# Seven ScalarE chunks in the last group, first ids loaded alone, fills in one go, late weights issued from SP

## The chip, the cores and the metric

One core of one Trainium2 chip. The metric is the device time of one execution in microseconds; the median of three runs is compared. A profiled execution, taken apart, gives the trace.

## What is computed

A recommendation tower over 1024 examples: 39 embedding rows of 16 numbers per example are gathered, three compressed-interaction (CIN) layers follow, and then a small network.

```
def _cin_layer(X0, Xi, W, b):                     # H = 128, F0 = 39, D = 16
    Wr = W.reshape(H, F0_, Fi)
    return jnp.einsum('hjk,bjd,bkd->bhd', Wr, X0, Xi) + b[None, :, None]
X0 = embedded_features                            # (1024, 39, 16), gathered by ids
Xi = X0
for W, b in Ws:                                   # three layers: W0, W1, W2
    Xi = _cin_layer(X0, Xi, W, b)
    res.append(Xi.sum(axis=2))
h = jnp.concatenate([concat(res), dense_ctx], axis=1)
h = jnp.maximum(h @ W_top1 + b_top1, 0.0)
h = jnp.maximum(h @ W_top2 + b_top2, 0.0)
y = h @ W_top3
```

## The kernel before

The batch is cut into 8 tiles of 128 examples, a tile into 16 groups of 8 examples (128 rows of example and dimension). Five engines run hand-ordered lists of instructions, held together by semaphores; nothing is planned at run time, and each engine works in order.

Gathers. `gather` (L433) fetches 128 embedding rows into `emb` with an indirect DMA from GpSimd's queue. There are 320 of them, in units: the first four units are half quarters of 16 examples with 5 gathers each, later units are quarters of 32 examples with 10. GpSimd issues the first 23 (`AHEAD`) as soon as VectorE has added table bases to ids (L748), and the rest between its additions, 4 or 3 or 2 in a group (`GATHERS`, L125). SP writes each landed unit to a DRAM buffer `turned` (L311), reads it back turned as `x_f` (L317), and then as 18 rotated copies `x_lay` (L326). For the first two units the rotated copies are not read from DRAM: TensorE makes them from `x_f` by matmuls with the constant `spread` (`first_fill`, L803), six fills that ScalarE and VectorE copy out of PSUM (`first_copy`, L329).

Layer 0. VectorE multiplies rotated copies into `z` (`products`, L650), one call a group; TensorE turns a pair of groups into `cin0` by 7 matmuls (`layer0`, L812), fourteen records in the trace since a plain f32 matmul leaves two. ScalarE and VectorE split the result into `x1_hi` and `x1_lo`.

Layer 1. For each group TensorE multiplies `x1` with W1 (`three_passes`, L825) in ten chunks of four j (the last has three): five chunks for ScalarE (banks `y_act`) and five for VectorE (banks `y_dve`), in the order of `ORDER` (L100). ScalarE scales its chunks into `scaled` (L489), GpSimd adds them up in `parts` (L444), four additions a group, and then VectorE multiplies and adds its own five chunks onto the same `parts` (`multiply_add`, L690), one instruction for a j, and reduces (`x2_sum`, L706). VectorE's chunks of a group are worked off while TensorE does the next group. Two groups later TensorE makes `G` (`g_matmul`, L856), which ScalarE copies into `g_sb`; G needs `x_diag`, loaded by SP (`load_diagonal`, L389).

Layer 2 and the top. After 16 groups, `layer2` (L866) multiplies `g_sb` with W2, and three small layers follow. For tiles 0 to 6 this runs among the first groups of the next tile, for the last tile alone at the end (L1002 to L1014).

The start. SP issues all small loads (L349 to L358) and ScalarE the four loads of W1 (L619). TensorE waits for six constants (L983), then runs `WARM_TO - WARM_FROM` steps of four matmuls on the identity, each step behind one more issued gather (L985 to L988), then three fills, layer 0 of the first pair, the other three fills, and the tiles. In group 3 ScalarE issues the loads of W2 and the top weights (`load_late`, L598). In the first tile VectorE takes the products 4 to 11 at places of their own (`PRODUCTS_FIRST`, `PRODUCTS_LATER`, L116 and L117): a number of the first list comes behind the first chunk of a group, one of the second at the end of the group.

Of the kernel before, what the change touches and what calls it, by code (L numbers as in the profile page):

```python
# [29 lines left out]
P = 128  # L30
B, F, D, H = 1024, 39, 16, 128
# [62 lines left out]
GQ = UNITS[-1].gathers  # L94
NDENSE, N1, N2 = 16, 512, 256
# [20 lines left out]
PRODUCTS_FIRST = {2: 5, 4: 7, 6: 9, 7: 11}  # L116
PRODUCTS_LATER = {1: 4, 3: 6, 5: 8, 6: 10}  # L117
# [5 lines left out]
WARM_FROM, WARM_TO, WARM_STEP = 3, 15, 4  # L123
AHEAD = 23
GATHERS = [4, 3] + [3, 2] * (TILES * GPT // 2 - 1)  # L125
# [21 lines left out]
def dve_j(m):  # L147

    return range(JC * (AC + m), min(JC * (AC + m) + JC, F))
# [17 lines left out]
def dlrm_cin_kernel(nc, tables, ids, bases, dense_t, w0a, w0b, b0, w1_t, b1, w2_t, b2,  # L167
                    wt1, bt1, wt2, bt2, wt3, identity, spreads, row_mask, turned, out):
    ctx = ExitStack()
    with ctx:  # L170
# [69 lines left out]
        first_banks = [y_dve[2], y_dve[0], y_dve[1], g_ps, y_dve[2], y_dve[0]]  # L240

        s_ids = sem("ids_loaded")
        s_rows = sem("rows_added")
# [104 lines left out]
        def _(sp):  # L348
            sp.dma_start(ids_sb[:, :], ids).then_inc(s_ids, 16)  # L349
            sp.dma_start(bases_sb[:, :], bases).then_inc(s_ids, 16)  # L350
# [7 lines left out]
            sp.dma_start(parts[:, B1, :], bass.AP(b1.tensor, 0, [[0, P], [1, H]])).then_inc(s_const, 16)  # L358

# [46 lines left out]

            def body(t, first, last):
# [24 lines left out]
        def _(pool):  # L432
            def gather(n):  # L433

                q = n // GQ
                if n % GQ == 0 and q >= RING:
                    pool.wait_ge(s_turned, turns_done(q - RING))
# [11 lines left out]
            def body(t, first, last):  # L449
                for i in range(GPT):  # L450
# [3 lines left out]
                    for m in range(1, AC):  # L454
# [17 lines left out]
        def _(act):  # L472
# [91 lines left out]
            def body(t, first, last):  # L564
                for i in range(GPT):
# [32 lines left out]
            def load_late():  # L598

                act.dma_start(w2[:, :, :], w2_t).then_inc(s_w2, 16)  # L600
                act.dma_start(wt1_z[:, :, :], wt1[0:3 * H, :].rearrange("(l p) n -> p l n", p=P)).then_inc(s_top, 16)
                act.dma_start(wt2_sb[:, :, :], wt2.rearrange("(l p) n -> p l n", p=P)).then_inc(s_top, 16)
                act.dma_start(wt3_sb[:, :], wt3).then_inc(s_top, 16)
                act.dma_start(bt1_sb[:, :], bt1).then_inc(s_top, 16)
                act.dma_start(bt2_sb[:, :], bt2).then_inc(s_top, 16)
                act.wait_ge(s_pad, 2)
                act.dma_start(wt1_dense[0:NDENSE, :], wt1[3 * H:3 * H + NDENSE, :]).then_inc(s_top, 16)

# [40 lines left out]
        def _(dve):  # L649
# [40 lines left out]
            def multiply_add(t, i, m):  # L690

                wait(dve, s_ydve, t, GPT * DC, DC * i + m + 1)
                if m == 0:
# [3 lines left out]
                    wait(dve, s_pool, t, GPT * POOL_STEPS, POOL_STEPS * (i + 1))  # L697
                bank = y_dve[DVE_BANK[m]]
                for k, j in enumerate(dve_j(m)):
# [6 lines left out]
            def x2_sum(t, i):  # L706

                wait(dve, s_steps, t, GPT * STEPS, STEPS * (i + 1))
# [5 lines left out]
            def body(t, first, last):  # L714
                for i in range(GPT):
# [3 lines left out]
                    if first and i < 2 * ZLEAD:  # L719
# [27 lines left out]
            dve.wait_ge(s_ids, 32)  # L747
# [333 lines left out]
```

## Time and profile before

| what | us |
|---|---|
| median of 3 runs | 1348.38 (1347.62 to 1351.68) |
| profiled execution | 1353.15 |
| its span, first to last instruction | 1351.1 |
| TensorE busy in the span | 1307.2 (97%) |
| VectorE busy | 1077.1 (80%) |
| GpSimd busy | 1048.8 (78%) |
| ScalarE busy | 856.6 (63%) |
| mean granted clock of TensorE | 0.989 |

A granted clock of 1.00 is 2.4 GHz and 0.50 is 1.2 GHz. Busy times count instructions between their start and end, so an engine that is 97% busy may still run part of it at half clock. Shares over the whole span hide the stages: the kernel has a start of some tens of microseconds, a long uniform middle, and an end of about 25 us behind the last group.

### The profile page before, as it was taken

How to read it: one execution, taken by the hardware profiler on the slowest of the kernel's cores; microseconds unless marked ns; L12 is line 12 of the kernel's file. 1: busy time of each engine (PE TensorE's matmuls, PEld its weight loads, DVE VectorE, ACT ScalarE, POOL GpSimd, SP SyncE). 2: the span in 40 equal slices, each digit the busy share in tenths (PEclk: the TensorE clock that was granted, in tenths of full speed). 3: DMA queues.
4: the chain of work that ended last, by engine and by line, in shares of the span. 5: the costliest groups of instructions: out<-in, count | busy, mean ns of one | idle time of the engine just before them, and what ended most of it. 6: DMA issues, size and time to landing. Idle time of an engine off the chain costs nothing.

```text
span 1351.1 us, 22904 instructions
## 1 busy us (share of the span) xinstructions
PE 1307.2 (97%) x6280; PEld 1077.0 (80%) x6280; DVE 1077.1 (80%) x2846; ACT 856.6 (63%) x2873; POOL 1048.8 (78%) x836
## 2 busy tenths in 40 slices
PE   4868999999999999999999999999999999999998
PEld 4656888888888787888888888887888878888887
DVE  2756999589977999688996899868996789968884
ACT  1534777477756677567775677657775677756773
POOL 5656899589976899678996799868997789967662
PEclk9878999999999999999999999999999999999999
DMA  5251022222211222202222111222222022220100
GB/s 136 51 169 48 13 51 55 54 53 51 46 36 35 55 54 55 53 5 53 54 55 54 46 37 37 51 50 54 55 53 53 6 55 55 55 54 18 40 1 1
DMA packets 132485, 66.01 MB, mean 49 GB/s; under 512 B 100911, under 2 KB 108793, under 8 KB 132229
## 3 DMA queue, kind: packets, MB, share of 16 engines
q1 hardware_dynamic: 119477, 55.42, 16.2%
q0 software_dynamic: 10240, 2.64, 2.6%
q10 hardware_dynamic: 2640, 6.49, 1.4%
q8 instruction: 50, 0.82, 0.2%
q14 instruction: 78, 0.64, 0.2%
HBM read 57.78 MB, written 4.13 MB: 46 GB/s over the span
## 4 chain that ended last, share of the span: by engine, by line
PE 92%; DVE 3%; issue 1%; POOL 1%; DMA 1%; ACTq 1%; ACT 1%; SPq 0%; DVEq 0%; POOLq 0%
PE y_act L829 32%; PE y_dve L829 30%; PE cin L820 14%; PE misc L874 5%; PE g_ps L863 5%; DVE parts L703 2%; PE misc L886 1%; PE y_dve L988 1%; POOL parts L447 1%; PE misc L896 1%; DVE z L665 1%; PE misc L799 1%; DMA parts<-in_b 1%; DVE w_lo L744 1%; PE misc L888 0%
## 5 line engine op out<-in xcount | busy, mean ns | idle before, releaser
L497 ACT ACTIVATE scaled<-y_act,x_bd 128x128 f32<-128x128 f32 x2560 | 723.4, 373 | 426.7 <-PE y_act L829 400.5
L703 DVE SCALAR_TENSOR_TENSOR parts<-y_dve,x_bd,parts 128x128 f32<-128x128 f32 x2432 | 668.8, 340 | 218.4 <-PE y_dve L829 217.3
L447 POOL TENSOR_TENSOR parts<-parts,scaled 128x512 f32<-128x512 f32 x384 | 571.9, 1489 | 123.4 <-ACT scaled L497 103.5
L438 POOL DMA_INDIRECT emb<-in_tables,rows x320 | 308.8, 965 | 61.9 <-POOL parts L447 27.3
L829 PE MATMUL y_act<-w_hi,x_hi 128*128 128x512 f32 x640 | 325.4, 508 | 7.0 <-ACT scaled L497 7.0
L829 PE MATMUL y_dve<-w_hi,x_hi 128*128 128x512 f32 (+1 forms) x640 | 288.0, 450 | 1.9 <-DVE parts L703 1.9
L820 PE MATMUL cin<-z,w 117*128 117x256 f32 (+1 forms) x896 | 272.4, 387 | 13.5 <-DVE z L665 13.5
L829 PE MATMUL y_act<-w_hi,x_lo 128*128 128x512 f32 x640 | 253.0, 395 | 0.0
L829 PE MATMUL y_act<-w_lo,x_hi 128*128 128x512 f32 x640 | 251.9, 394 | 0.0
L829 PE MATMUL y_dve<-w_hi,x_lo 128*128 128x512 f32 (+1 forms) x640 | 245.4, 383 | 0.0
L829 PE MATMUL y_dve<-w_lo,x_hi 128*128 128x512 f32 (+1 forms) x640 | 244.7, 382 | 0.0
L447 POOL TENSOR_TENSOR parts<-scaled 128x512 f32<-128x512 f32 x128 | 167.8, 1311 | 92.3 <-issue 48.0
L820 PEld LDWEIGHTS cin<-z,w 117*128 117x128 f32 (+1 forms) x896 | 172.5, 194 | 49.2 <-DVE z L665 11.9
L665 DVE TENSOR_TENSOR z<-x_lay 117x1024 f32<-117x1024 f32 x128 | 208.0, 1626 | 1.6 <-ACT x_lay L334 1.6
L711 DVE TENSOR_REDUCE x<-parts 128x128 f32<-128x640 f32 x128 | 166.7, 1303 | 4.4
L829 PEld LDWEIGHTS y_act<-w_hi,x_hi 128*128 128x128 f32 x640 | 120.8, 189 | 41.5 <-ACT scaled L497 15.2
L829 PEld LDWEIGHTS y_dve<-w_hi,x_hi 128*128 128x128 f32 x640 | 120.9, 189 | 36.0 <-DVE parts L703 14.7
L829 PEld LDWEIGHTS y_act<-w_hi,x_lo 128*128 128x128 f32 x640 | 120.8, 189 | 27.3
L829 PEld LDWEIGHTS y_act<-w_lo,x_hi 128*128 128x128 f32 x640 | 121.7, 190 | 21.7 <-issue 0.6
L829 PEld LDWEIGHTS y_dve<-w_lo,x_hi 128*128 128x128 f32 x640 | 121.5, 190 | 21.7
L829 PEld LDWEIGHTS y_dve<-w_hi,x_lo 128*128 128x128 f32 x640 | 120.7, 189 | 21.7
L486 ACT COPY g_sb<-g_ps 128x320 f32<-128x320 f32 x128 | 96.4, 753 | 8.9 <-PE g_ps L863 8.9
(71 smaller groups left out, 620.7 us busy)
## 6 DMA issues: line engine op xcount, KB each, us to landing
x_lay<-turned SPq DMA_DIRECT2D x540, 78.0 KB
emb<-in_tables,rows POOLq DMA_INDIRECT x320, 2.5
x_diag<-x_bd SPq DMA_DIRECT2D x256, 9.8 KB
w<-in_w_t ACTq DMA_DIRECT2D x1, 2496.0 KB, 11.2
x_f<-turned SPq DMA_DIRECT2D x30, 78.0 KB
turned<-emb SPq DMA_DIRECT2D x30, 72.0 KB
g_sb<-in_w_t ACTq DMA_DIRECT2D x3, 640.0 KB, 7.8
turned<-emb SPq DMA_DIRECT2D x30, 48.0 KB
```

The lines of the kernel that those rows point to most:

```text
L438: nc.gpsimd.indirect_dma_start(out=emb[:, q % RING, n % GQ * D:(n % GQ + 1) * D], out_offset=None, in_=tables, in_offset=bass.IndirectOffs ...
L447: nc.gpsimd.tensor_tensor(out_, a, b, ALU.add).then_inc(s_pool, 1)
L486: nc.scalar.copy(g_sb[:, :, GB * i:GB * i + GB].rearrange("k j b -> k b j"), g_ps[:, 0:GB * FJ].rearrange("k (b j) -> k b j", b=GB)).then_ ...
L497: ins = nc.scalar.activation(to[:, k * H:(k + 1) * H], y_act[(AC * i + m) % ACT_BANKS][:, k * H:(k + 1) * H], ACT.Copy, scale=x_bd[:, i, j ...
L665: nc.vector.tensor_tensor(to.rearrange("r (m n) c -> r m n c", m=NA), lay[:, 0:NA, :].unsqueeze(2).broadcast_to([KR, NA, NB, P]), lay[:, N ...
L703: nc.vector.scalar_tensor_tensor(out=acc, in0=bank[:, k * H:(k + 1) * H], scalar=x_bd[:, i, j:j + 1], in1=acc, op0=ALU.mult, op1=ALU.add). ...
L711: nc.vector.tensor_reduce(x2[:, i % 2, :], parts[:, first:first + JC + 1, :].rearrange("p s h -> p h s"), AX_X, ALU.add).then_inc(s_x2, 1)
L744: nc.vector.tensor_tensor(w1_lo[:, cols], w1_raw[:, cols], w1_hi[:, cols].bitcast(F32), ALU.subtract).then_inc(s_w1lo, 1)
L820: ins = nc.tensor.matmul(cin0, w0[0:rows, k, :], z[0:rows, pair % 2, k, :], start=(k == 0), stop=(k == KT - 1))
L829: ins = nc.tensor.matmul(bank[:, 0:hi - lo], x[:, i % 4 * P:(i % 4 + 1) * P], w[:, lo:hi], start=(p == 0), stop=(p == 2))
L863: nc.tensor.matmul(g_ps[:, 0:GB * FJ], x2[:, i % 2, :], x_diag[:, q % 2, i % QG, :, :], start=True, stop=True).then_inc(s_g, 1)
L874: ins = nc.tensor.matmul(misc[:, 0:P], w2[:, j, :], g_sb[:, j, :], start=(j == 0), stop=(j == F - 1))
```

## The change

In the start:

- SP loads only the first 20 columns of ids and bases (the first four units, `FIRST_GATHERS`), then the six constants, and behind them W0 and the other 300 columns. VectorE adds bases in two parts; GpSimd waits for the second part ahead of gather 20. ScalarE issues its W1 loads only when the first ids have landed.
- The warm matmuls wait for gathers 4 to 10 (7 steps of 4) in place of 3 to 14 (12 steps of 4). The six fills run back to back, three for each half as `x_f` lands, into banks of their own, then 10 more warm matmuls, then layer 0. What waited for the first-half copies between the fills is gone; all copies are waited for ahead of the tiles.
- `PRODUCTS_FIRST` and `PRODUCTS_LATER` put the products 4 to 7 in groups 1 to 3, and from group 4 on the normal place (`i + ZLEAD`) holds.
- `AHEAD` is 24 and the first two groups issue 3 gathers each; after group 1 thirty are issued, as before.
- `load_late` is issued by SP, in tile 0 behind `lay_out(t, 3)`, and no longer by ScalarE.

In the end: the last group has seven chunks for ScalarE and three for VectorE (`LAST_ORDER`), so six additions on GpSimd and 11 steps on VectorE; G of group 14 comes behind all VectorE chunks of group 15; eight plain matmuls on the identity (`WARM_LAST`) stand ahead of the last G.

```
+LAST_AC, LAST_DC = 7, 3
+LAST_ORDER = [("act", 0), ("act", 1), ("dve", 0), ("act", 2), ("dve", 1), ("act", 3), ("dve", 2), ("act", 4),
+              ("dve", 3), ("act", 5), ("dve", 4), ("act", 6)]
+WARM_LAST = 8
-PRODUCTS_FIRST = {2: 5, 4: 7, 6: 9, 7: 11}
-PRODUCTS_LATER = {1: 4, 3: 6, 5: 8, 6: 10}
+PRODUCTS_FIRST = {1: 4, 3: 7}
+PRODUCTS_LATER = {1: 5, 2: 6}
-WARM_FROM, WARM_TO, WARM_STEP = 3, 15, 4
-AHEAD = 23
-GATHERS = [4, 3] + [3, 2] * (TILES * GPT // 2 - 1)
+WARM_FROM, WARM_TO, WARM_STEP, WARM_MORE = 4, 11, 4, 10
+AHEAD = 24
+GATHERS = [3, 3] + [3, 2] * (TILES * GPT // 2 - 1)
...
-        first_banks = [y_dve[2], y_dve[0], y_dve[1], g_ps, y_dve[2], y_dve[0]]
+        first_banks = [y_dve[2], y_dve[0], y_dve[1], g_ps, y_act[1], y_act[0]]
...
+            def load_ids(gs, loaded):
+
+                sp.dma_start(ids_sb[:, gs], ids[:, gs]).then_inc(loaded, 16)
+                sp.dma_start(bases_sb[:, gs], bases[:, gs]).then_inc(loaded, 16)
+
+            load_ids(slice(0, FIRST_GATHERS), s_ids_first)
             sp.dma_start(ident[:, :], identity).then_inc(s_const, 16)
-            sp.dma_start(w0_two[:, 0], w0a).then_inc(s_w0, 16)
-            sp.dma_start(w0_two[:, 1], w0b).then_inc(s_w0, 16)
-            sp.dma_start(spread, spreads).then_inc(s_const, 16)
...
+            sp.dma_start(spread, spreads).then_inc(s_const, 16)
+            sp.dma_start(w0_two[:, 0], w0a).then_inc(s_w0, 16)
+            sp.dma_start(w0_two[:, 1], w0b).then_inc(s_w0, 16)
+            load_ids(slice(FIRST_GATHERS, ALL_GATHERS), s_ids)
...
                 lay_out(t, 3)
+                if first:
+                    load_late()
...
+                if n == FIRST_GATHERS:
+                    pool.wait_ge(s_rows, 2)
...
-                    for m in range(1, AC):
+                    for m in range(1, act_chunks(t, i)):
...
-                    if first and i == 3:
-                        load_late()
-                    for m in range(AC):
+                    for m in range(act_chunks(t, i)):
...
+            act.wait_ge(s_ids_first, 32)
             for n in range(W1_LOADS):
...
-                    if first and i < 2 * ZLEAD:
+                    if first and i < ZLEAD:
...
-            pe.wait_ge(s_xf_first[0], 16)
-            for m in range(FILLS // 2):
-                first_fill(m)
+            for half in range(2):
+                pe.wait_ge(s_xf_first[half], 16)
+                for m in range(half * FILLS // 2, (half + 1) * FILLS // 2):
+                    first_fill(m)
+            for k in range(WARM_MORE):
+                nc.tensor.matmul(misc[:, 0:P], ident[:, :], ident[:, :], start=True, stop=True)
             pe.wait_ge(s_w0sum, 1)
             for k in range(KT):
                 layer0(0, 0, k)
             x_two_waits(0, 0)
             x_stage_two(0, 0)
-            pe.wait_ge(s_first_act, 1)
-            pe.wait_ge(s_first_dve, 1)
-            for m in range(FILLS // 2, FILLS):
-                first_fill(m)
+            pe.wait_ge(s_first_act, 4)
+            pe.wait_ge(s_first_dve, 2)
             tiles(pe, body)
             t, early = TILES - 1, N1 // P - 1
-            for m in range(DC):
+            for m in range(LAST_DC):
                 dve_chunk(t, GPT - 1, m)
-                if m == 1:
-                    g_matmul(t, GPT - 2)
+            g_matmul(t, GPT - 2)
             last_top1(t, range(early), 0)
+            wait(pe, s_y, t, 1, 0)
+            wait(pe, s_xbd, t, QUARTERS, QUARTERS)
+            for k in range(WARM_LAST):
+                nc.tensor.matmul(misc[:, 0:P], ident[:, :], ident[:, :], start=True, stop=True)
             g_matmul(t, GPT - 1)
```

## Rows read from the trace of the kernel before

**Rows 1.** windows by stage: busy us (count) per engine, TensorE clock, DMA share

```profile
0.00:45.72 45.72, 25.84 (x138) 22.51 (x138) 12.44 (x24) 8.47 (x10) 23.64 (x27) 0.93 0.47 121
45.72:71.99 26.27, 19.70 (x81) 14.49 (x81) 25.48 (x44) 15.73 (x55) 21.42 (x17) 0.97 0.16 32
71.99:147.22 75.23, 63.79 (x239) 49.79 (x238) 46.29 (x127) 37.87 (x130) 46.53 (x39) 0.85 0.36 99
147.22:219.42 72.20, 72.20 (x321) 58.54 (x320) 65.80 (x177) 51.83 (x176) 66.32 (x53) 1.00 0.22 51
...
36.34:42.65 6.31, 6.31 (x15) 4.58 (x16) 1.53 (x5) 0.00 (x0) 2.04 (x2) 0.50 0.42 84
```

**Rows 2.** waits of PE, 70 to 148 us: total us, times, longest us

```profile
PE cin L820 <- DVE z L665: 10.3, 3, 5.2
PE y_act L829 <- ACT scaled L497: 6.3, 1, 6.3
```

**Rows 3.** timeline, first 30 us, SP, VectorE, GpSimd: start, us, queue or engine, line

```profile
1.23 0.42 SPq L350 DMA_DIRECT2D bases_sb<-in_bases  x1
...
7.76 0.49 DVE L748 CUSTOM_DVE_ANT_0 rows<-ids_sb,bases_sb 128x640 uint16<-128x640 uint16 x1 [7.76 <-DMA bases_sb<-in_bases]
...
8.54 1.09 POOL L438 DMA_INDIRECT emb<-in_tables,rows  x1 [8.09 <-DVE rows L748]
...
17.20 0.39 SPq L311 DMA_DIRECT2D turned<-emb  x1
...
19.46 0.34 SPq L317 DMA_DIRECT2D x_f<-turned  x1
...
22.76 1.39 SPq L311 DMA_DIRECT2D turned<-emb  x3
```

**Rows 4.** tile view, us to landing: gather issued at 8.54, at 14.93, x_f reads

```profile
DMA to landing us min/median/max: 6.5/6.5/6.5
...
DMA to landing us min/median/max: 2.4/2.4/2.4
...
DMA to landing us min/median/max: 1.8/1.8/1.8
```

**Rows 5.** timeline, TensorE: warm matmuls, fills, layer 0, first chunk for ScalarE

```profile
16.72 13.68 PE L988 MATMUL y_dve<-ident 128*128 128x128 f32 x96 [16.72 <-DMA parts<-in_b]
...
30.33 2.85 PE L808 MATMUL y_dve<-x_f,scaled 60*117 60x256 f32 x12
...
36.34 6.31 PE L820 MATMUL cin<-z,w 117*128 117x256 f32 x14 [3.16 <-DVE z L665]
...
45.72 0.50 PE L829 MATMUL y_act<-w_hi,x_hi 128*128 128x512 f32 x1
```

**Rows 6.** groups of instructions, 45 to 72 us: VectorE's w1_low and products

```profile
L744 DVE TENSOR_TENSOR w_lo<-g_sb,w_hi 128x256 fp32r<-128x256 f32 x10 | 9.8, 1053 | 0.0
...
L665 DVE TENSOR_TENSOR z<-x_lay 117x1024 f32<-117x1024 f32 x4 | 6.9, 1741 | 0.8 <-ACT x_lay L334 0.8
```

**Rows 7.** timeline, 60 to 90 us: GpSimd, SP, ScalarE

```profile
66.78 1.76 POOL L438 DMA_INDIRECT emb<-in_tables,rows  x1 [0.16 <-POOL parts L447]
...
73.38 8.57 SPq L326 DMA_DIRECT2D x_lay<-turned  x18
...
88.20 2.17 ACT L497 ACTIVATE scaled<-y_act,x_bd 128x128 f32<-128x128 f32 x8 [9.00 <-issue]
```

**Rows 8.** timeline of the end: GpSimd, ScalarE, VectorE, TensorE

```profile
1322.45 4.16 POOL L447 TENSOR_TENSOR parts<-parts,scaled 128x512 f32<-128x512 f32 x3 [0.44 <-POOL parts L447]
...
1324.05 1.18 ACT L497 ACTIVATE scaled<-y_act,x_bd 128x128 f32<-128x128 f32 x4
...
1327.72 5.00 DVE L703 SCALAR_TENSOR_TENSOR parts<-y_dve,x_bd,parts 128x128 f32<-128x128 f32 x19
...
1334.04 0.81 PE L863 MATMUL g_ps<-x_diag,x 128*128 128x320 f32 x2 [1.98 <-DVE x L711]
...
1335.64 8.97 PE L874 MATMUL misc<-g_sb,w 128*128 128x128 f32 x78 [0.34 <-ACT g_sb L486]
```

More of the change, by code:

```diff
@@ L94 @@
 GQ = UNITS[-1].gathers
+FIRST_GATHERS = UNITS[FIRST_UNITS].first
 NDENSE, N1, N2 = 16, 512, 256
@@ L107 @@
 POOL_STEPS = AC - 1
+LAST_STEPS = F - LAST_AC * JC
 B1 = JC
@@ L144, in act_j, with is_last, act_chunks, dve_chunks @@
     return range(JC * m, JC * m + JC)
-def dve_j(m):
-    return range(JC * (AC + m), min(JC * (AC + m) + JC, F))
+def is_last(t, i):
+    return t == TILES - 1 and i == GPT - 1
+def act_chunks(t, i):
+    return LAST_AC if is_last(t, i) else AC
+def dve_chunks(t, i):
+    return LAST_DC if is_last(t, i) else DC
+def dve_j(t, i, m):
+    first = JC * (act_chunks(t, i) + m)
+    return range(first, min(first + JC, F))
 def w1_js(n, parts):
@@ L405, in load_dense, with load_late @@
                 sp.dma_start(dense[0:NDENSE, :], dense_t[:, t * P:(t + 1) * P]).then_inc(s_dense, 16)
+            def load_late():
+                sp.dma_start(w2[:, :, :], w2_t).then_inc(s_w2, 16)
+                sp.dma_start(wt1_z[:, :, :], wt1[0:3 * H, :].rearrange("(l p) n -> p l n", p=P)).then_inc(s_top, 16)
+                sp.dma_start(wt2_sb[:, :, :], wt2.rearrange("(l p) n -> p l n", p=P)).then_inc(s_top, 16)
+                sp.dma_start(wt3_sb[:, :], wt3).then_inc(s_top, 16)
+                sp.dma_start(bt1_sb[:, :], bt1).then_inc(s_top, 16)
+                sp.dma_start(bt2_sb[:, :], bt2).then_inc(s_top, 16)
+                sp.wait_ge(s_pad, 2)
+                sp.dma_start(wt1_dense[0:NDENSE, :], wt1[3 * H:3 * H + NDENSE, :]).then_inc(s_top, 16)
             def body(t, first, last):
@@ L629, in _ @@
             w1_high(3)
+            for m in (3, 5):
+                act.wait_ge(s_spread, m + 1)
+                first_copy(nc.scalar.copy, m, s_first_act)
             act.wait_ge(s_const, 16 * 6)
@@ L695, in multiply_add @@
                         wait(dve, s_xbd, t, QUARTERS, i // QG + 1)
-                    wait(dve, s_pool, t, GPT * POOL_STEPS, POOL_STEPS * (i + 1))
+                    wait(dve, s_pool, t, GPT * POOL_STEPS, POOL_STEPS * i + act_chunks(t, i) - 1)
                 bank = y_dve[DVE_BANK[m]]
-                for k, j in enumerate(dve_j(m)):
+                for k, j in enumerate(dve_j(t, i, m)):
                     acc = slabs(i)[:, k, :]
@@ L706, in x2_sum @@
             def x2_sum(t, i):
-                wait(dve, s_steps, t, GPT * STEPS, STEPS * (i + 1))
+                wait(dve, s_steps, t, GPT * STEPS, STEPS * i + (LAST_STEPS if is_last(t, i) else STEPS))
                 wait(dve, s_g, t, GPT, i - 1)
@@ L745, in w1_low, with add_bases @@
                                         ALU.subtract).then_inc(s_w1lo, 1)
-            dve.wait_ge(s_ids, 32)
-            nc.vector.tensor_tensor(rows[:, :], ids_sb[:, :], bases_sb[:, :], ALU.add).then_inc(s_rows, 1)
+            def add_bases(gs):
+                nc.vector.tensor_tensor(rows[:, gs], ids_sb[:, gs], bases_sb[:, gs], ALU.add).then_inc(s_rows, 1)
+            dve.wait_ge(s_ids_first, 32)
+            add_bases(slice(0, FIRST_GATHERS))
             nc.vector.memset(wt1_dense[:, :], 0.0).then_inc(s_pad, 1)
@@ L947, in body @@
                     before = (t, i - 1) if i > 0 else None if first else (t - 1, GPT - 1)
-                    for c, (to, m) in enumerate(ORDER):
+                    for c, (to, m) in enumerate(LAST_ORDER if is_last(t, i) else ORDER):
                         if c == 6:
```

33 lines of the change are left out of this document (10 added, 23 removed).

## The prediction

> **What bounds the kernel now.** I read it by stages first, with the windows view [rows 1]; its bounds are starts of matmuls: 45.72 us is the first chunk of group 0, 71.99 the G matmul in group 2, 147.22 that in group 8, 219.42 that in group 0 of the second tile. In the last of these stretches TensorE is busy without a gap at a granted clock of 1.00 (2.4 GHz), while VectorE is busy 65.80 of 72.20 us. So the middle is bound by TensorE, at 72.20 / 8 = 9.03 us a group, and nothing that the change does touches it. What can be won lies ahead of 147.22 and behind the last group. Six groups at 9.03 us would take 54.2 us; from 71.99 to 147.22 they take 75.23, so 21.1 us are lost there. The waits view [rows 2] says why: three waits for products in z, 10.3 us with the longest 5.2 (that one ends at 71 us, before this stretch), and one of 6.3 us for ScalarE. That leaves 5.1 + 6.3 = 11.4 us idle, which is 75.23 - 63.79 [rows 1]. The other 9.7 us are TensorE at half clock behind each gap (mean 0.85).
>
> Then the start in order of time. Ids land and are added at 7.76, the first gather starts at 8.54, unit 0's rows can be written back at 17.20, unit 1's at 22.76 [rows 3]. TensorE runs its 96 warm records from 16.72 without a pause to 30.4, and only then the fills [rows 5], though the x_f that they read was asked for at 19.46 [rows 3] and needs 1.8 us [rows 4]. So until 30.4 the warm matmuls are the bound, not the data. Behind the fills TensorE waits 3.16 us for z and then runs layer 0 at a clock of 0.50 (1.2 GHz), 6.31 us [rows 1, 5]. Last the end: GpSimd's additions, VectorE's 19 steps and its reduction, G, then layer 2 [rows 8].
>
> **First ids alone.** The issue of bases started at 1.23 [rows 3]. Two transfers of 20 columns with nothing in front should land as an x_f read does, 1.8 us after issue [rows 4], so at about 3.1; with the add and the step to GpSimd (8.54 - 7.76 = 0.78 at most) the first gather starts at about 3.6, 4.9 us earlier. Unit 1 then lands at 22.76 - 4.9 = 17.9. Unit 0 does not gain as much. A gather issued at 8.54, with the loads of W1 and W0 in flight, took 6.5 us to land, one at 14.93 took 2.4 [rows 4]. In the changed kernel W1 waits for ids, so the same bytes are in flight from about 4 to 15 us and lie over all of unit 0's gathers. I take unit 0 to land when they end, at about 16.5; the bounds are 11 (2.4 us each, no hindrance) and 17.2 (no gain).
>
> The Trainium skill (DMA: Bandwidth & Descriptors, Queues, rings and completion order) says that each DMA engine serves the queues that have work for it in turn, one packet at a time. By that rule unit 0 would not be held up by the bulk, and the time would be the rival "nothing holds unit 0" below; the 6.5 us row speaks against it.
>
> The second part of ids and the wait for it ahead of gather 20 cost nothing while that part lands before gather 20 is due, at about 3.6 + 20 x 1.3 = 30 us (ten gathers took (22.76 - 2.4 - 8.54) / 9 = 1.3 each; before, the last of SP's loads had landed at 16.72 [rows 5]). W1 later by about 3 us is hidden: W1 is first needed by chunks behind layer 0.
>
> **Warm matmuls, fills, layer 0.** Seven steps are 56 records; the last step waits for gather 10, issued by about 22.76 - 2.4 - 4.9 = 15.5 and done 1 us later, so they end near 17.4. x_f of unit 0 comes at 16.5 + (19.46 - 17.20) + 1.8 = 20.6. TensorE is idle for 3.2 us, as long as the 3.16 us behind which it ran at 0.50 [rows 5, 1]. So I take the first three fills at half clock: 2 x 2.85 = 5.7, to 26.3; x_f of unit 1 has come by about 24. The second three take 2.85 at full clock, to 29.1. Twenty warm records at 8.97 / 78 = 0.115 [rows 8] take 2.3, to 31.4; meanwhile z is made from the first half. Layer 0 at full clock takes 6.31 / 2 = 3.15 and ends at 34.6; before it was 36.34 + 6.31 = 42.65. That is 8.1 us. Before, the chunks started at 45.72, 3.07 later, because half of the fills stood between; now x1 alone does, which I estimate at 1.15 from the same gap less 2 us of fills. So chunks start at 35.7, 10.0 us earlier.
>
> **Group 0 to the G of group 2.** This took 26.27 us, of which 19.70 busy [rows 1]. VectorE is the bound: ten pieces of w1_low cost it 9.8 us [rows 6] ahead of its first chunk, and that stays. Products 4 and 5 now both come within group 1's work, so product 5 no longer stands behind one more chunk of 4 steps (4 x 5.00 / 19 = 1.05) [rows 8]; the gap of TensorE shortens and with it the half clock behind it (about 0.6), and products at their mean of 1.74 [rows 6] in place of the slow ones save about 1. I take 2.7 off, 23.6 us; the bounds are 0 and 6.6 (all idle time gone). G comes at 35.7 + 23.6 = 59.3, 12.7 us earlier.
>
> **Groups 2 to 8.** The products 6 to 11 are a group earlier, so the two later waits for z go. load_late leaves ScalarE's queue, where its issues cost 9.00 us in which ScalarE did nothing [rows 7] and TensorE waited 6.3. With the gaps the half clock goes. I take the whole 21.1 us. What is late next: product 8 in group 4 needs the lays of the fifth unit. The last gather of that unit started at 66.78 and the last lay was issued by 81.95 [rows 7], so with landing 17 us pass; from the end of group 1 on VectorE to the product lie two groups and a chunk, 20 us by 9.03. The cover is 3 us. The 24th gather ahead is 1.3 us on GpSimd, idle there.
>
> On SP, late weights hold what is queued behind them: the load of dense, the diagonal of quarter 2, the first lay_out of tile 1. By the same 15 us of gathers and lays, SP is free 1.7 groups after group 5, the weights hold it one group more (9.00), the diagonal takes under another, and its G comes in group 10, so some 8 us are left. It costs nothing.
>
> **The end.** GpSimd's three last additions end at 1322.45 + 4.16 = 1326.61, 1.39 each; ScalarE's fifth chunk ends at 1325.23 [rows 8]. Two more chunks of 1.18 are done at 1327.6, two more additions at 1329.4. VectorE, which started its last 19 steps at 1327.72, starts 1.7 later, but makes 11 steps: 8 x 5.00 / 19 = 2.1 fewer. Gain 0.4; bounds -0.7 (additions slowed) and +1. The eight plain matmuls are 16 records, 1.84 us, inside a wait of 1.98 [rows 8]. The clock over the whole end is 1.00 already as far as the records tell, so I give them nothing; without the cover they would cost up to 1.84.
>
> **The sum.** 12.7 + 21.1 + 0.4 = 34.2 us off the profiled span of 1351.1, 1317 in that execution, whose own time was 1353.15, 2.05 above its span. The median of the runs shown is 1348.38, 4.8 below the profiled one; the same saving gives 1348.4 - 34.2 = **1314**.
>
> **The rivals.**
> - *Nothing holds unit 0* (or its clock stays up). The first fills follow the warm matmuls without a gap, to 20.3, the second three stand behind unit 1's x_f at about 23, layer 0 ends at 31.3. That saves 3.3 more: 1311. Against it is the 6.5 us landing; for it that the bulk may end sooner. With VectorE's wait gone as well (another 3.9) 1307. Chance 0.25 together.
> - *A new wait takes the place of the old one.* If lays miss the 3 us of cover, or VectorE is still behind in groups 2 to 4, TensorE stops again and pays half clock. Half of the 21.1 us comes back: 1324. For it: VectorE was busy 25.48 of 26.27 us in groups 0 to 2 [rows 1]. Against it: 46.29 of 75.23 later. Chance 0.22.
> - *Little in groups 0 to 2 and at the start*: unit 0 at 17.2 and later, all fills and layer 0 slow. Another 6 us back: 1320. Chance 0.1.
> - *Slower than before*: late weights clog SP. Its diagonals and lays stand behind them, and TensorE stops in group 10 and in the next tile. The cover is some 8 us; to be slower by 4 us the hold would have to last 8 + 34 + 4 = 46 us, five times the 9.00 that ScalarE paid. Chance 0.02.
> - *The last group doesn't do what it is arranged for*: 0.7 us worse in place of 0.4 better, 1315; too little to tell.
>
> **How the numbers follow.** Forecast 0.41; the rivals as given. The range takes in the optimistic start (1307) and the half-lost gain of groups 2 to 8 (1324). A measurement of this kernel tells about 0.3%, 4 us, from no change: faster by more 0.96, within 0.02, slower 0.02.
>
> **What would show it.** First gather near 3.6; unit 0's write-back on SP at 16 to 17, unit 1's by 19.5; layer 0 ending at 31 to 35, its records at 3.15 us in all; the G of group 2 at 59, that of group 8 at 59 + 54 = 113 with no wait for z above 1 us and ScalarE's "issue" gap gone; VectorE's last chunk starting 1.7 us later against the end of TensorE's work, with 11 steps. I am wrong if the stretch from the G of group 2 to that of group 8 takes more than 58 us, or if the first gather starts after 5.

## The result and the profile after

| | before | after |
|---|---|---|
| median, us | 1349.24 (1347.62 to 1351.68) | 1327.70 (1326.99 to 1328.58) |
| ratio, 95% interval | | 0.9839 (0.9822 to 0.9856) |
| profiled execution, its span | 1353.15, 1351.1 | 1326.99, 1325.2 |

The change saves 21.5 us where 34.2 were forecast, and 1327.7 lies outside the range of 1306 to 1324. By places of the profiled executions:

| us | before | forecast | after |
|---|---|---|---|
| first gather | 8.54 | 3.6 | 3.69 |
| unit 0's x_f asked for | 19.46 | 18.8 | 21.40 |
| first chunk for ScalarE | 45.72 | 35.7 | 40.47 |
| G of group 2 | 71.99 | 59.3 | 64.78 |
| G of group 8 | 147.22 | 113 | 119.82 |
| last G but two to last G | 12.93 | 12.5 | 12.74 |
| last G to the end | 17.06 | 17.06 | 18.58 |

Executions of one kernel differ in how long TensorE's clock is low in the first 40 us and behind the last G, and a trace shows one of them, so the mean granted clock of the others is given below where it decides.

The windows view of the kernel after, with the same bounds as [rows 1] and then finer ones at the start (columns as there; the last but two is TensorE's granted clock, 1.00 being 2.4 GHz and 0.50 being 1.2):

```profile
0.00:40.47 40.47, 25.37 (x118) 21.77 (x119) 12.52 (x26) 8.90 (x11) 24.83 (x28) 0.87 0.55 136
40.47:64.78 24.31, 20.41 (x80) 15.49 (x81) 16.72 (x40) 15.23 (x54) 19.67 (x14) 0.93 0.16 32
64.78:119.82 55.04, 54.22 (x240) 43.73 (x238) 49.71 (x133) 38.00 (x130) 50.56 (x41) 1.00 0.37 102
119.82:192.00 72.18, 72.18 (x321) 58.58 (x320) 65.75 (x177) 51.80 (x176) 66.35 (x53) 1.00 0.30 78
...
24.00:26.00 2.00, 2.00 (x8) 1.52 (x7) 0.22 (x1) 0.58 (x1) 1.39 (x3) 0.65 0.22 34
26.00:34.00 8.00, 8.00 (x23) 5.92 (x22) 5.20 (x9) 3.97 (x5) 6.47 (x6) 0.50 0.44 82
34.00:36.00 2.00, 2.00 (x16) 2.00 (x16) 0.00 (x0) 0.00 (x0) 1.02 (x2) 0.79 0.44 98
```

Groups 2 to 8 now run like the middle: 54.22 us busy of 55.04 at full clock, against 63.79 of 75.23 at 0.85. The middle itself is unchanged. What is missing lies ahead of 40 us, where TensorE ran at half clock from about 24 to 35 us. The timeline of the kernel after, GpSimd and SP, answers to [rows 3]:

```profile
3.69 1.09 POOL L481 DMA_INDIRECT emb<-in_tables,rows  x1 [3.24 <-DVE rows L780]
...
16.14 0.38 SPq L334 DMA_DIRECT2D turned<-emb  x1
21.40 0.35 SPq L340 DMA_DIRECT2D x_f<-turned  x1
21.79 1.40 SPq L334 DMA_DIRECT2D turned<-emb  x3
24.76 0.34 SPq L340 DMA_DIRECT2D x_f<-turned  x1
```

The first gather is 4.85 us earlier and unit 0's rows can be written back 1.06 earlier, but the write takes 5.26 us (16.14 to 21.40) where it took 2.26, so x_f comes 1.94 later than before. The loads of W1 stand beside it. They were issued about 2.5 us later than before, as they wait for the first ids, but landed 6 us later. Tile view, us from issue to landing: W1's four loads before (the last, issued at 2.1, took the longest), then the last load after, issued at 4.6:

```profile
DMA to landing us min/median/max: 4.8/7.1/10.9
...
DMA to landing us min/median/max: 14.4/14.4/14.4
```

So W1 was in at 13.0 before and at 19.0 after. TensorE, answering to [rows 5]:

```profile
12.25 9.14 PE L1023 MATMUL y_dve<-ident 128*128 128x128 f32 x56 [12.25 <-DMA scaled<-in_spreads]
23.25 4.19 PE L845 MATMUL y_dve<-x_f,scaled 60*117 60x256 f32 x12 [1.87 <-DMA x_f<-turned]
27.24 1.91 PE L845 MATMUL g_ps<-x_f,scaled 60*117 60x256 f32 x4
28.95 3.62 PE L845 MATMUL y_act<-x_f,scaled 60*117 60x256 f32 x8
32.49 3.60 PE L1029 MATMUL misc<-ident 128*128 128x128 f32 x20
35.93 3.19 PE L857 MATMUL cin<-z,w 117*128 117x256 f32 x14
```

Behind a wait of 1.87 us the clock falls, and most of the fills (the second three, 1.91 + 3.62, wholly) and half of the twenty warm records run at half of it. Layer 0 runs at full clock, as forecast (3.19 against 6.31). Then the low parts of W1 and what follows, VectorE (its first line answers to [rows 6]):

```profile
42.73 3.44 DVE L775 TENSOR_TENSOR w_lo<-g_sb,w_hi 128x256 fp32r<-128x256 f32 x10
53.73 1.13 DVE L734 SCALAR_TENSOR_TENSOR parts<-y_dve,x_bd,parts 128x128 f32<-128x128 f32 x4 [7.56 <-POOL parts L490]
```

GpSimd beside it:

```profile
43.77 3.53 POOL L490 TENSOR_TENSOR parts<-scaled 128x512 f32<-128x512 f32 x1 [8.45 <-ACT scaled L540]
47.45 1.28 POOL L490 TENSOR_TENSOR parts<-parts,scaled 128x512 f32<-128x512 f32 x1
```

The ten pieces cost VectorE 3.44 us, not 9.8, yet its first chunk waits 7.56 us for GpSimd. The end, TensorE, answering to [rows 8]:

```profile
1293.88 0.70 PE L898 MATMUL g_ps<-x_diag,x 128*128 128x320 f32 x2
...
1302.83 1.95 PE L1046 MATMUL misc<-ident 128*128 128x128 f32 x16
1306.62 0.81 PE L898 MATMUL g_ps<-x_diag,x 128*128 128x320 f32 x2 [1.84 <-DVE x L742]
...
1308.21 10.49 PE L909 MATMUL misc<-g_sb,w 128*128 128x128 f32 x78 [0.34 <-ACT g_sb L529]
```

Behind the last G the clock falls, so layer 2 takes 10.49 us for the 8.97 of [rows 8].

### The profile page after: what moved, and what is told of

Read it like the earlier page. It is cut to its first block, busy times and chain, and to the rows that moved or that the text cites. A ratio compares the mean times of both kernels' runs of the same rounds, so it can differ in the third digit from the quotient of the medians.

```text
span 1325.2 us, 22899 instructions
## 1 busy us (share of the span) xinstructions
PE 1300.6 (98%) x6276; PEld 1075.6 (81%) x6276; DVE 1070.2 (81%) x2839; ACT 859.0 (65%) x2881; POOL 1053.8 (80%) x838
## 4 chain that ended last, share of the span: by engine, by line
PE 92%; DVE 3%; POOL 2%; issue 2%; DMA 1%; ACT 1%; POOLq 0%; SPq 0%; DVEq 0%; ACTq 0%
PE y_act L866 32%; PE y_dve L866 30%; PE cin L857 14%; PE misc L909 5%; PE g_ps L898 5%; DVE parts L734 2%; POOL parts L490 2%; PE misc L921 1%; PE misc L931 1%; PE misc L836 1%; POOL emb L481 1%; DMA emb<-in_tables,rows 1%; PE misc L923 0%; ACT scaled L540 0%; DVE z L696 0%
## 5 line engine op out<-in xcount | busy, mean ns | idle before, releaser
L866 PE MATMUL y_dve<-w_hi,x_hi 128*128 128x512 f32 x638 | 285.9, 448 | 4.3 <-DVE parts L734 4.0
L857 PE MATMUL cin<-z,w 117*128 117x256 f32 (+1 forms) x896 | 266.0, 379 | 0.2 <-DVE z L696 0.2
L866 PE MATMUL y_dve<-w_hi,x_lo 128*128 128x512 f32 x638 | 244.0, 382 | 0.0
L866 PE MATMUL y_dve<-w_lo,x_hi 128*128 128x512 f32 x638 | 243.3, 381 | 0.0
L857 PEld LDWEIGHTS cin<-z,w 117*128 117x128 f32 (+1 forms) x896 | 168.9, 190 | 33.1 <-DVE z L696 0.7
L866 PEld LDWEIGHTS y_act<-w_lo,x_hi 128*128 128x128 f32 x642 | 121.9, 190 | 21.5
L866 PEld LDWEIGHTS y_dve<-w_lo,x_hi 128*128 128x128 f32 x638 | 120.8, 189 | 21.4
```

What stands on the lines that cost most here:

```text
L857: ins = nc.tensor.matmul(cin0, w0[0:rows, k, :], z[0:rows, pair % 2, k, :], start=(k == 0), stop=(k == KT - 1))
L866: ins = nc.tensor.matmul(bank[:, 0:hi - lo], x[:, i % 4 * P:(i % 4 + 1) * P], w[:, lo:hi], start=(p == 0), stop=(p == 2))
```

## The experiments

Ratios are to the kernel before, run on the same chip. "Chunks" is the start of the first chunk for ScalarE, "G2" and "G8" the G of group 2 and of group 8 in the profiled execution. Five of the kernels have one and the same start (after, late_on_act, old_products, old_end, warm_last_14), and their chunks stand at 40.47 to 42.43. So up to 2 us between two single traces ahead of the chunks tell nothing, and the trace of the kernel after is the earliest of the five.

| run | median us | ratio (95%) | chunks | G2 | G8 |
|---|---|---|---|---|---|
| after | 1327.70 | 0.9839 (0.9822 to 0.9856) | 40.47 | 64.78 | 119.82 |
| before_again | 1350.50 (one execution) | | 44.02 | 70.31 | 143.46 |
| middle_only | 1330.25 | 0.9850 (0.9833 to 0.9866) | 44.70 | 68.09 | 123.13 |
| old_products | 1336.35 | 0.9889 (0.9867 to 0.9910) | 42.43 | 69.62 | 130.49 |
| late_on_act | 1332.51 | 0.9868 (0.9851 to 0.9884) | 41.83 | 66.13 | 126.97 |
| warm_two_more | 1324.44 | 0.9820 (0.9801 to 0.9839) | 36.08 | 60.37 | 115.43 |
| w1_half_late | 1329.56 | 0.9847 (0.9831 to 0.9864) | 42.65 | 66.94 | 122.00 |
| half_late_warm | 1327.05 | 0.9830 (0.9813 to 0.9846) | 41.07 | 65.37 | 120.38 |
| w1_low_ahead | 1325.17 | 0.9804 (0.9767 to 0.9840) | 40.43 | 62.49 | 117.55 |
| warm_and_low | 1320.99 | 0.9778 (0.9762 to 0.9794) | 40.47 | 62.57 | 117.61 |
| w1_behind_both | 1319.18 | 0.9771 (0.9753 to 0.9789) | 33.83 | 55.92 | 111.00 |
| w1_behind_alone | 1318.49 | 0.9760 (0.9742 to 0.9778) | 32.73 | 56.95 | 111.98 |
| ids_together | 1320.82 | 0.9773 (0.9752 to 0.9793) | 40.27 | 64.58 | 119.62 |
| w1_at_once | 1321.17 | 0.9781 (0.9765 to 0.9798) | 41.48 | 65.79 | 120.83 |
| old_end | 1328.52 | 0.9836 (0.9820 to 0.9851) | 42.06 | 66.37 | 121.43 |
| warm_last_14 | 1328.11 | 0.9838 (0.9820 to 0.9856) | 41.94 | 66.72 | 120.89 |

**before_again.** The kernel before, unchanged.

> The kernel before, unchanged, profiled a second time. Theory A (the saving was overrated because the one profiled execution of before, 4.8 us above the median, had stalls of its own): the stretch from the G of group 2 to that of group 8 is about 71 us here, not 75.2, and the span about 1346. Theory B (the profiled execution is typical in its stages and only longer as a whole): that stretch is again 75 us.

Groups 2 to 8 took 73.15 us here (143.46 - 70.31), 2.1 less than the 75.23 from which the prediction took its 21.1, and G8 came 3.8 us earlier. That is between the two theories (71 and 75): some 2 us of that saving belonged to one execution. The end differed too: layer 2 took 10.10 us here and 8.97 in the first trace of the same kernel.

**middle_only.** The kernel before with the products' new places and the late weights on SP.

```diff
-PRODUCTS_FIRST = {2: 5, 4: 7, 6: 9, 7: 11}
-PRODUCTS_LATER = {1: 4, 3: 6, 5: 8, 6: 10}
+PRODUCTS_FIRST = {1: 4, 3: 7}
+PRODUCTS_LATER = {1: 5, 2: 6}
-                    if first and i < 2 * ZLEAD:
+                    if first and i < ZLEAD:
...
-                    if first and i == 3:
-                        load_late()
...
                 lay_out(t, 3)
+                if first:
+                    load_late()
```

> The kernel before with two parts of the change alone: the new places of products 4 to 11, and the late weights issued by SP. Theory A (the forecast's reading of groups 2 to 8): the waits for z and the 9 us issue gap go, from the G of group 2 to that of group 8 about 55 us in place of 73 to 75, 18 to 20 us off the time, nearly the whole saving of the change. Theory B (these parts only pay behind the new start): half of it or less.

20.2 us of saving (1350.46 - 1330.25): nearly the whole of the change, whose saving is 21.5. Start and end together add 1.3 by these two numbers, each against the kernel before on its own chip, and the two ratios' intervals overlap. Groups 2 to 8 take 55.04, as in the kernel after.

**old_products and late_on_act.** The changed kernel with one half of the middle undone in each: the old places of the products, or

```diff
-                if first:
-                    load_late()
...
+                    if first and i == 3:
+                        load_late()
```

with load_late's DMAs on ScalarE's queue again.

> Changed kernel with products 4 to 11 at their old places. Theory A: the waits for z come back in groups 2, 4 and 6 with slow matmuls behind each, 10 to 13 us more than the changed kernel. Theory B (the waits came from the late start of VectorE alone): 4 us or less.

> Changed kernel with the late weights back on ScalarE in group 3. Theory A: ScalarE's 9 us of issue come back, TensorE waits 6 us and runs slow behind it, 8 to 9 us more than the changed kernel. Theory B (the gap is hidden now that products come earlier): 3 us or less.

Waits of TensorE, 60 to 128 us, of old_products (total us, times, longest us):

```profile
PE cin L857 <- DVE z L696: 10.7, 3, 5.6
```

The same view of late_on_act:

```profile
PE y_act L866 <- ACT scaled L527: 4.0, 1, 4.0
```

The three waits for z and the one for ScalarE [rows 2] come back, each with its own edit. The groups 2 to 8 take 60.87 (130.49 - 69.62) and 60.84 (126.97 - 66.13) in place of 55.04, 5.8 more each, and old_products loses another 2.9 ahead of G2 (27.2 from its chunks in place of 24.3). With both gaps, as before, it is 18.1 (73.15 - 55.04): more than twice 5.8, so neither half alone has the saving. By the medians the two lose 8.7 and 4.8 us against the kernel after, each between what its two theories expected (10 to 13 or at most 4, and 8 to 9 or at most 3). In the kernel after no queue pays for the move: SP issues load_late from 113.38 to 121.03 and nothing behind it stalls TensorE.

**warm_two_more.** `WARM_TO` 11 to 13 in the changed kernel: 72 warm records in place of 56 ahead of the fills.

> Changed kernel with two more steps of warm matmuls (gathers 11 and 12), 16 records at 0.115 us, which fill the 1.87 us in which TensorE waited for the first x_f. Theory A (the half clock from 24.7 to 35 us comes from that gap): the 24 fill records and 20 warm records run at 2.4 GHz, chunks for ScalarE start about 4 us earlier (36 in place of 40.5), 4 us off the time. Theory B (the fills' data bound the start): 0.5 us or less.

TensorE of this run:

```profile
12.01 10.70 PE L1023 MATMUL y_dve<-ident 128*128 128x128 f32 x72 [12.01 <-DMA scaled<-in_spreads]
23.20 2.85 PE L845 MATMUL y_dve<-x_f,scaled 60*117 60x256 f32 x12 [0.48 <-DMA x_f<-turned]
...
31.54 3.19 PE L857 MATMUL cin<-z,w 117*128 117x256 f32 x14
```

x_f came as late as in the kernel after (asked for at 21.32), the fills started at the same time, and yet layer 0 starts 4.39 us earlier: with 0.48 us of wait in front the clock stays at 1.00, and that alone is worth 4.4 us at G2 between these two traces. Two of the four executions took 1322.8 us at a mean clock of 0.997, this one among them; the other two took 1326.08 and 1327.68 at 0.995 and 0.994, so by these clocks 16 more records don't cover the wait each time.

**w1_half_late and half_late_warm.** W1's third and fourth load issued behind unit 0's write-back; the second run has 72 warm records as well.

```diff
-            for n in range(W1_LOADS):
+            def w1_load(n):
...
+            w1_load(0)
+            w1_load(1)
...
                 write_turned(act, 0, which)
+            w1_load(2)
+            w1_load(3)
```

> Changed kernel, but the third and fourth load of W1 are issued behind unit 0's write-back on ScalarE's queue. Theory A (the write-back, 5.3 us in place of 2.3, stands behind W1 and W0 in flight): write-back to x_f request about 2.5 us, unit 0 on SP at 14 to 16, the first fill at 19 to 20 in place of 23.25, 3 to 4 us off. Theory B (the gathers themselves are the bound and the transfers only shift): first fill at 23, no change.

> Both edits: third and fourth W1 load behind the write-back, and two more warm steps. Theory A: fills start at 19 to 20 or as soon as the warm matmuls end, at 2.4 GHz throughout, chunks for ScalarE at 33 to 35, 5 to 7 us off. Theory B: no more than one edit alone.

SP of w1_half_late:

```profile
16.44 0.39 SPq L334 DMA_DIRECT2D turned<-emb  x1
19.15 0.35 SPq L340 DMA_DIRECT2D x_f<-turned  x1
19.54 1.40 SPq L334 DMA_DIRECT2D turned<-emb  x3
24.71 0.33 SPq L340 DMA_DIRECT2D x_f<-turned  x1
```

Unit 0's write takes 2.71 us, so 2.55 of the 3.00 us by which it was longer than before came from W1's bulk. But the bulk now stands beside unit 1, whose write takes 5.17 where it took 2.97. Two of unit 0's three writes are issued on ScalarE's queue, behind W1 itself; unit 1's three are all on SP's, so there it is the bulk of another queue that delays them. And x_f itself, asked for at 19.15, released the fills only at 23.77, behind a wait of 2.60 us (half_late_warm: 1.98, fills at 23.85); half clock followed in both. No gain: the wait moved.

**w1_low_ahead.** `W1_MIDDLE` 10 to 20: all low pieces of W1 ahead of products 2 and 3.

> Changed kernel with all pieces of w1_low made ahead of the first x1_low, in the 6.5 us in which VectorE waits there. Theory A (GpSimd's first addition of 3.5 us stands behind w1_low, and VectorE's first chunk waits 7.6 us for GpSimd): the first addition takes 1.3 us, VectorE's first chunk starts 2 us earlier, the G of group 2 comes 2 to 3 us earlier. Theory B (TensorE or ScalarE sets group 0): first addition short, the G of group 2 unmoved.

GpSimd of this run:

```profile
43.74 1.27 POOL L490 TENSOR_TENSOR parts<-scaled 128x512 f32<-128x512 f32 x1 [8.72 <-ACT scaled L540]
```

With VectorE's ten pieces out of its way the addition takes 1.27 us for 3.53, VectorE's first chunk starts at 51.43 for 53.73, and G2 is 2.29 earlier with the chunks where they were. The median doesn't tell it: the four executions lie between 1317.78 and 1327.76.

**warm_and_low.** Both edits together.

> The changed kernel with two more warm steps ahead of the fills (WARM_TO 13) and all pieces of w1_low ahead of products 2 and 3 (W1_MIDDLE 20). Each alone brought the G of group 2 forward, by 4.4 and 2.3 us. Theory A (one shortens the half-clock stretch, the other the wait of VectorE's first chunk for GpSimd; two places in a row): the G of group 2 at 64.8 - 6.7 = 58 us, that of group 8 at 113, the time near 1321. Theory B (with layer 0 earlier the low pieces themselves are late, so the second gain is gone): G of group 2 no earlier than 60.4, the time near 1324.

The median, 1320.99, is what the added gains would give. The trace shows the other case: x_f asked for at 21.20, a wait of 1.54 us ahead of the fills, half clock behind it, and G2 at 62.57, the gain of the low pieces alone. That execution took 1325.01 at a mean clock of 0.995; the other four, 1318.89 to 1321.34 at 0.999 and 1.000. By these clocks 72 records cover the late x_f in most executions only; the others weren't traced.

**w1_behind_both and w1_behind_alone.** W1's third and fourth load wait for the write-backs of both units; the first run has the two edits above too, the second nothing else.

```diff
...
             w1_high(1)
+            act.wait_ge(s_turned, 16 * TURNS * 2)
+            w1_load(2)
+            w1_load(3)
             for m in (0, 2):
```

> As the run before it, and the third and fourth load of W1 are issued only when both first units are written back. Theory A (what made the write-backs 5.3 us is the bulk of W1 beside them): unit 0 from its write to its x_f request 2.7 us as with half of W1 late, unit 1 now 2.7 us too in place of 5.2, so layer 0 starts near 31 or earlier and the G of group 2 comes near 57; the chunks must not stand for W1's second half, which lands at about 31. Theory B (the writes themselves are slow, or W1's second half is now late for VectorE's low pieces): unit 1 takes 5 us again, or its wait goes to the low pieces and the G of group 2 is at 60 or later.

> The changed kernel with one edit: the third and fourth load of W1 are issued when both first units are written back (warm matmuls and the order of w1_low as in the changed kernel). Theory A (the bulk beside the write-backs is the whole of the missed start): x_f requests at 17.2 and 20.8 us, no half clock behind the 56 warm records, layer 0 at 29 to 30 and chunks at 34 to 35, the G of group 2 at 58 to 59 (a w1_low order worth 2.3 us later than with all three edits), the time near 1321. Theory B (the 72 warm records or the order of w1_low carry it): half clock in the fills, chunks at 38 or later, the time 1324 or more.

Timeline of w1_behind_alone, SP:

```profile
15.12 0.39 SPq L334 DMA_DIRECT2D turned<-emb  x1
17.38 0.35 SPq L340 DMA_DIRECT2D x_f<-turned  x1
17.88 1.39 SPq L334 DMA_DIRECT2D turned<-emb  x3
20.77 0.34 SPq L340 DMA_DIRECT2D x_f<-turned  x1
```

And TensorE of the same run:

```profile
11.07 8.90 PE L1030 MATMUL y_dve<-ident 128*128 128x128 f32 x56 [11.07 <-DMA scaled<-in_spreads]
19.91 2.85 PE L852 MATMUL y_dve<-x_f,scaled 60*117 60x256 f32 x12
22.98 1.12 PE L852 MATMUL g_ps<-x_f,scaled 60*117 60x256 f32 x4 [0.23 <-DMA x_f<-turned]
...
28.09 3.19 PE L864 MATMUL cin<-z,w 117*128 117x256 f32 x14
```

With 56 warm records the write-back takes the 2.26 us of the kernel before, the fills follow without a wait, the clock stays at 1.00, and chunks start at 32.73 (forecast 35.7), G8 at 111.98 (forecast 113). The saving is 32.5 us (1350.98 - 1318.49), against 34.2 forecast for the change. So W1's second half is the whole of what the start missed against its forecast; the two other edits add nothing that the times tell (1319.18 against 1318.49). Both versions beat both kernels; the four executions of w1_behind_both lie within 1.6 us, those of w1_behind_alone within 4.8.

**ids_together and w1_at_once.** The first edit undone: in ids_together the ids come in one load and W1 isn't held; in w1_at_once only the hold is taken away.

```diff
-            act.wait_ge(s_ids_first, 32)
             for n in range(W1_LOADS):
```

> The changed kernel with the first edit undone: all ids in one load, one addition, W1 not held for them; SP's other new order, the fills in one go and the middle stay. Theory A (first ids alone brought unit 0 no earlier, because the loads of W1 that now follow the ids stand beside its write-back): first gather at 8.5 us as in the kernel before, yet the x_f request of unit 0 at 18.8 to 19.5 in place of 21.4 and that of unit 1 at 25 to 26 in place of 24.8; the fills wait between the two halves, the G of group 2 at 63 to 68, the time 1326 to 1331. Theory B (first ids alone is worth the 4.9 us by which the first gather comes earlier): the G of group 2 at 69 or later, the time 1332 or more.

> The changed kernel with W1 issued at the start, as in the kernel before, and the ids still in two loads. Theory A (holding W1 until the first ids have landed is what puts its second half beside unit 0's write-back; with the ids in one load and no hold W1 had landed by then and the time was 1320.8): x_f of unit 0 is asked for 2.3 to 2.9 us behind its write, at 17 to 19 us, the half clock in the fills is gone or rare, the time 1317 to 1322. Theory B (it is the split of the ids, whose second part and addition now stand elsewhere, and not the hold): the write-back of unit 0 still takes 5 us, chunks at 40, the time 1326 to 1329.

Both beat the kernel after by about 7 us, ids_together below anything that was expected of it. So first ids alone, with W1 held behind them, costs, and the hold is the half that does. But the way there isn't quite the expected one: x_f was asked for at 20.89 and 21.27, as late as in the kernel after, though the write-back of w1_at_once took 2.26 again (19.01 to 21.27), because without the hold W1 is in by 9.9, but the ids land later (first gather 7.49) and so do the spreads that the warm records wait for. TensorE of w1_at_once:

```profile
14.56 9.24 PE L1022 MATMUL y_dve<-ident 128*128 128x128 f32 x56 [14.56 <-DMA scaled<-in_spreads]
23.73 2.85 PE L844 MATMUL y_dve<-x_f,scaled 60*117 60x256 f32 x12
26.89 1.87 PE L844 MATMUL g_ps<-x_f,scaled 60*117 60x256 f32 x4 [0.32 <-DMA x_f<-turned]
```

The warm records end at 23.8 and not at 21.4, so next to no wait stands ahead of the fills. In both profiled executions the clock fell a little later nevertheless, in ids_together behind 1.78 us of wait between the two halves of the fills (1326.89 and 1326.57 us, mean clock 0.995 and 0.996). The other three of each took 1318.35 to 1323.20 and 1319.92 to 1321.20 at 0.996 to 1.000. 0.005 of 1325 us is 6.6 us, most of the 8.5 between ids_together's ends. What those executions did record by record wasn't seen.

**old_end and warm_last_14.** The changed kernel with the end undone (5 and 5 chunks, the old order, no plain matmuls), and with `WARM_LAST` 14 for 8.

> The changed kernel with the end undone: five and five chunks in the last group, the old order, the G of the last but one group behind the second chunk, no plain matmuls ahead of the last G. Theory A (the end is worth a few tenths of a us, as its steps counted): from the G of the 14th group of the last tile to the last G 12.9 us in place of 12.7, layer 2 behind it at 9 to 10.5 us, the time within 0.3% of the changed kernel's 1327.7. Theory B (the plain matmuls keep the clock behind the last G and this is worth 1.5 us and more): the clock behind the last G falls further than in the changed kernel, and the stretch from there to the end is over 20 us where the changed kernel had 18.6.

> The changed kernel with 14 plain matmuls in place of 8 ahead of the last G, so that they fill the 1.84 us that TensorE still waited there. Theory A (the half clock behind the last G comes from that wait): with no wait left layer 2 takes 9.0 in place of 10.5 us, and the time is 1.5 us less. Theory B (the clock falls there or not from one execution to the next, whatever is in the wait): layer 2 between 9 and 10.5, the time within 0.1%.

TensorE of old_end, the last G and layer 2:

```profile
1309.27 0.78 PE L897 MATMUL g_ps<-x_diag,x 128*128 128x320 f32 x2 [2.18 <-DVE x L741]
...
1310.83 10.46 PE L908 MATMUL misc<-g_sb,w 128*128 128x128 f32 x78 [0.34 <-ACT g_sb L528]
```

TensorE of warm_last_14, from the plain matmuls on:

```profile
1304.45 3.29 PE L1046 MATMUL misc<-ident 128*128 128x128 f32 x28
1308.25 0.81 PE L898 MATMUL g_ps<-x_diag,x 128*128 128x320 f32 x2 [0.51 <-DVE x L742]
...
1309.84 8.97 PE L909 MATMUL misc<-g_sb,w 128*128 128x128 f32 x78 [0.34 <-ACT g_sb L529]
```

old_end needs 13.14 us from the last G but two (1296.13) to the last, 0.40 more than the change: the new end is worth what the prediction gave it. Eight plain matmuls don't decide the clock. In the twelve traces with them TensorE waits 1.83 or 1.84 us ahead of the last G each time, and layer 2 takes 8.97 in two (late_on_act, w1_at_once) and 9.78 to 10.60 in ten. Without them it takes 8.97 and 10.10 in the two traces of the kernel before, behind the same wait (1.98 and 1.97), and 10.33 and 10.46 in middle_only and old_end. So it differs from one execution to the next, and one trace at 8.97 with 14, whose median (1328.11) is no lower, doesn't show that they hold it.

## Why the prediction missed

The forecast for the profiled execution was a span of 1351.1 - 34.2 = 1316.9. Measured 1325.2: 8.3 more, of which 6.3 stood by G8 (119.82 for 59.3 + 54.2 = 113.5), 1.5 behind the last G and 0.2 ahead of it. Another 4.8 came from the base, and the median is 0.7 above the profiled execution. That is the miss of 13.7, within 0.3.

- **First ids alone: failed, and by far the largest term.** The first gather (3.6, measured 3.69) and unit 0's landing (16.5, measured 16.14) came as worked out. Unit 1's write didn't (by 19.5, measured 21.79): SP stood in unit 0's wait. What failed was the sentence "W1 later by about 3 us is hidden: W1 is first needed by chunks behind layer 0", and with it the bulk "in flight from about 4 to 15 us". W1 was in flight until 19.0, and W0's addition waited until 19.86. W1 isn't needed early, but its transfers are beside what is. The term priced for the write-back was 2.26 us and measured 5.26; w1_behind_alone restored the 2.26 and with it a start 3 us better than forecast (chunks at 32.73), and w1_at_once restored the 2.26 by taking the hold away, though not the start of its profiled execution (41.48).
- **Warm matmuls: failed, hidden by luck.** They were to end near 17.4, one us behind the issue of gather 10. The 56 records couldn't start before 12.25, when the spreads landed, and took 9.14 us, so they ended at 21.39. The sum had no term for their own time. In the kernel after this only shortened the wait for x_f; in w1_behind_alone they are what holds the first fills (19.91).
- **The fills' clock: failed.** "I take the first three fills at half clock ... The second three take 2.85 at full clock". It was the other way round: the first three began at full clock (4.19), the second three ran at half (5.5), and it lasted into the warm records, to about 35 us. The idle time was shorter than forecast (1.87 for 3.2) and the clock fell anyway. Chunks came at 40.47 for 35.7, 4.8 late: 2.65 is the later first fill (23.25 for 20.6), 1.9 the stretch from there to layer 0 (12.68 for 10.8), the rest behind it. The 4.4 of warm_two_more is the whole price of the half clock, and the forecast had already put in 2.85 of it.
- **Group 0 to G2: right sum by a wrong step.** 24.31 for 23.6. "ten pieces of w1_low cost it 9.8 us [rows 6] ahead of its first chunk, and that stays": they cost 3.44, and GpSimd's addition behind them became the wait. The prediction took a duration for a cost of its own where it was a collision; w1_low_ahead took 2.3 of it away.
- **Groups 2 to 8: right.** 55.04 for 54.2, no wait for z above 0.2 us, ScalarE's gap gone, SP without a stall. The rival of a new wait there (1324) did not come about, and the one of little at the start (1320, chance 0.1) is the nearest to what did; late_on_act and old_products show either half to be needed.
- **The end: right for the new order** (0.4 against the old end on the same kernel, 0.2 against the profile before), **wrong for the clock behind it**: "The clock over the whole end is 1.00 already as far as the records tell". That was so in one execution of the kernel before and not in the next (layer 2 in 8.97 and 10.10), and the 1.5 us that the kernel after lost there is of that size.
- **The base: failed.** The prediction subtracted a saving read from an execution 4.8 us above the median from that median. before_again, 2.65 us faster than that execution, stalled 2.1 less in just the groups that the change repairs (73.15 for 75.23), so part of the stalls was counted where another execution didn't have it. One execution shows this, and for 2.1 of the 4.8. Against the profiled execution the sum stands at 1319.0.

The rival "nothing holds unit 0" (1311) describes the start of w1_behind_alone (layer 0 ending at 31.28 for 31.3), whose time is 1318.5. The prediction set a rule of the Trainium skill beside it (DMA: Bandwidth & Descriptors, Queues, rings and completion order), that each DMA engine serves its queues in turn, one packet at a time. What it drew from that, that bulk wouldn't hold unit 0 up, isn't what these traces show: the gathers that the kernel after issued from 3.69 to 9 us took 7.1 to 7.6 us to land beside the bulk, where one beside little took 2.4 [rows 4]. Whether the engines take turns by packets no run here shows.

## What to carry to other kernels

A load that is needed late isn't free to move: ask which small transfers on the critical path it will then run beside, and either hold its second half until they have landed (w1_behind_alone) or issue it early enough to be in ahead of them (w1_at_once). Where TensorE waits for a late transfer, price the wait and the half clock behind it, which lasted some 10 us here behind a wait of 1.87. And take a saving from stalls against the execution in which the stalls were read, or read a second execution first.

## What the runs showed of the hardware

Where VectorE's subtractions and GpSimd's additions met in these traces, one of them waited. Before, GpSimd's first addition came 0.34 us behind the first of VectorE's ten pieces and took 1.55 us, and the ten took 9.82; after, it came 1.04 us behind and took 3.53, and the ten took 3.44; apart, 1.27. Before, four additions of 5.42 us in all lay within VectorE's 9.82. The timeline of the kernel before, VectorE:

```profile
48.72 9.82 DVE L744 TENSOR_TENSOR w_lo<-g_sb,w_hi 128x256 fp32r<-128x256 f32 x10
```

And GpSimd, the same stretch:

```profile
49.06 1.55 POOL L447 TENSOR_TENSOR parts<-scaled 128x512 f32<-128x512 f32 x1 [10.39 <-ACT scaled L497]
...
51.76 1.28 POOL L447 TENSOR_TENSOR parts<-parts,scaled 128x512 f32<-128x512 f32 x1
...
54.19 1.28 POOL L447 TENSOR_TENSOR parts<-parts,scaled 128x512 f32<-128x512 f32 x1
...
56.61 1.31 POOL L447 TENSOR_TENSOR parts<-parts,scaled 128x512 f32<-128x512 f32 x1
```

The Trainium skill (SBUF — State Buffer, SBUF: two separate sides) calls the port pair that the two engines share an exclusive lock that the first comer holds for its whole instruction. Both traces agree that one waits for the other. Which one, the starts of the records don't tell: before, a subtraction that started at 51.2 took 2.18 us, and the addition that started at 51.76 its usual 1.28. In the trace after, VectorE's ten short instructions ran through in 3.44 us with the addition waiting.

The clock fell behind waits of 1.54 to 2.60 us ahead of the fills in all nine traces that had one (after, late_on_act, old_products, old_end, warm_last_14, w1_low_ahead, warm_and_low, w1_half_late, half_late_warm). It stayed up with waits of 0.48, 0.23 and none (warm_two_more, w1_behind_alone, w1_behind_both); in w1_at_once it fell with 0.32 in front. And a write-back of some 60 KB took 2.3 us or 5.3, by whether the bulk of W1's loads was in flight beside it.
